# Two attentions between projections: group 0's maxima computed inside the projections' last products, store waits moved, slot 1 loaded before slot 2

**Profiler page.** How to read it: one execution, slowest core, us unless ns; L and a number is a source line. 1 busy time by engine, 2 the same in 40 slices (tenths; PEclk the granted TensorE clock), 3 DMA queues, 4 the chain that set the end, 5 groups by cost and what they waited for, 6 DMA issues and landing times. The chain is left out here.

```text
span 1852.8 us, 35252 instructions
## 1 busy us (share of the span) xinstructions
PE 1719.7 (93%) x14412; PEld 897.2 (48%) x14412; DVE 1366.7 (74%) x2495; ACT 983.8 (53%) x1167; POOL 123.5 (7%) x220
## 2 busy tenths in 40 slices
PE   6996899999999999999799998899999999999697
PEld 3553433333333333333247676555555555554486
DVE  3774899999999999998275532367787777875586
ACT  2432177777777777778311111026666666667310
POOL 3323000000000000000000000100000000002000
PEclk9997999999999999999899999969999999999799
DMA  7767704343333232330533147833545454532221
GB/s 210 221 184 214 99 8 78 68 65 62 65 54 53 53 56 53 54 53 28 154 94 111 43 119 216 170 62 56 107 76 87 75 89 73 91 71 61 85 89 68
DMA packets 117209, 170.45 MB, mean 92 GB/s; under 512 B 21000, under 2 KB 58264, under 8 KB 116760
## 3 DMA queue, kind: packets, MB, share of 16 engines
q1 hardware_dynamic: 115224, 162.89, 39.6%
q0 software_dynamic: 1824, 5.31, 1.6%
HBM read 103.13 MB, written 64.73 MB: 91 GB/s over the span
## 5 line engine op out<-in xcount | busy, mean ns | idle before, releaser
L515 DVE TENSOR_REDUCE a_mxp<-a_ps_m 128x1 f32<-128x512 f32 x1024 | 634.3, 685 | 45.8 <-PE a_ps_m L383 42.1
L498 ACT ACTIVATE a_p<-a_ps_s 128x1024 f32<-128x1024 f32 x512 | 522.4, 1025 | 167.9 <-PE a_ps_s L423 160.1
L515 DVE TENSOR_REDUCE b_mxp<-b_ps_m 128x1 f32<-128x512 f32 (+3 forms) x768 | 382.3, 552 | 111.2 <-PE b_ps_m L383 104.0
L498 ACT ACTIVATE b_p<-b_ps_s 128x1024 f32<-128x1024 f32 (+3 forms) x384 | 308.5, 811 | 220.0 <-PE b_ps_s L423 217.0
L383 PE MATMUL a_ps_m<-a_slot_qk 62*128 62x512 f32 x640 | 239.3, 451 | 0.8
L423 PE MATMUL a_ps_s<-a_slot_qk 64*128 64x512 f32 x640 | 233.2, 445 | 1.3
L442 PE MATMUL a_ps_o<-a_p,a_slot_v 128*32 128x256 f32 x2560 | 205.6, 390 | 10.0 <-ACT a_p L498 5.4
L423 PEld LDWEIGHTS a_ps_s<-a_slot_qk 64*128 64x128 f32 x640 | 96.3, 185 | 129.0 <-issue 122.7
L383 PE MATMUL a_ps_m<-slot_qk 62*128 62x512 f32 x384 | 142.5, 460 | 0.4
L423 PE MATMUL a_ps_s<-slot_qk 64*128 64x512 f32 x384 | 136.2, 454 | 6.1 <-DMA slot_qk<-a_cturned 5.4
L442 PE MATMUL a_ps_o<-a_p,slot_memory 128*32 128x256 f32 x1536 | 123.6, 391 | 7.3 <-ACT a_p L498 3.2
(11 more groups left out here) (166 smaller groups left out, 2429.8 us busy)
## 6 DMA issues: line engine op xcount, KB each, us to landing
va_groups<-w_o SPq DMA_DIRECT2D x16, 512.0 KB, 3.6
ka_parts<-pa_parts SPq DMA_DIRECT2D x16, 512.0 KB, 3.8
qa_parts<-pa_parts SPq DMA_DIRECT2D x32, 256.0 KB, 3.7
kb_parts<-slot_memory SPq DMA_DIRECT2D x16, 512.0 KB, 3.8
qb_parts<-slot_memory SPq DMA_DIRECT2D x32, 256.0 KB, 3.4
vb_groups<-w_proj SPq DMA_DIRECT2D x16, 512.0 KB, 3.2
a_slot_qk<-qa_parts SPq DMA_DIRECT2D x60, 128.0 KB, 4.5
a_slot_qk<-ka_parts SPq DMA_DIRECT2D x48, 128.0 KB, 6.6
```

What stands on the lines that cost most here:

```text
L498: act.activation(p_sb[:, (2 * u + pair) % NP, :, off:CHUNK], ps_s[:, 2 * pair:2 * pair + 2, off:CHUNK], ACT.Exp, scale=scale).then_inc(exp ...
L515: dve.tensor_reduce(to, from_, AX.X, ALU.max).then_inc(piece_taken, 1)
```

**Timings so far.**

| what | value |
|---|---|
| time, median of 2 | 1848.49 us (1843.02 to 1853.97) |
| profiled execution | 1854.56 us, its span 1852.8 us |
| TensorE | 1719.7 us busy (93%) |
| VectorE | 1366.7 us (74%) |
| ScalarE | 983.8 us (53%) |
| maxima pieces of a on VectorE (L515) | x1024, mean 685 ns |
| maxima pieces of b on VectorE (L515) | x768, mean 552 ns |
| DMA | 170.45 MB, mean 92 GB/s |

**Computes.**

```python
x = x + attn_a(layernorm(x))     # 32 heads of 16, rotary q and k, k and v from a latent of 64, softmax over all 1024 keys
x = x + ffn(layernorm(x))        # x @ W.T + bias + low-rank term, folded into one 512x512 weight
x = x + attn_b(layernorm(x))     # 32 heads of 16, biases, causal, alibi: softmax(q k / 16 + slope * (key - query))
x = x + ffn(layernorm(x))        # x is [2, 1024, 512] float32
```

**Change tried.** Both attentions get an `Early` object ahead of the projections. It holds the three PSUM banks of the maxima, which the projections' last products therefore leave alone (they take turns in the other five), and emits the first pieces of group 0 inside the blocks of the projections: 24 pieces in a, 48 (all) in b. In b each of the last twelve products of TensorE gets a pair of pieces ahead of its first and of its middle step; the shift of the first half is done there too. The blocks of projections no longer end with a wait for stores; SyncE, GpSimd and ScalarE wait for them at the start of the attention. SyncE sets and loads slot 1 wholly before slot 2, GpSimd loads slot 2's k when slot 1's has landed, the four first `keep_clock` products are gone, and `AHEAD` of b is 48 instead of 52. Group 0 of b has no pieces in its first two units. Slot 0 of a is loaded two shares at a time. In `Output` the reciprocals take the place of the denominators in memory.

```diff
-    AHEAD = PPU * (13 if causal else 11)
+    AHEAD = PPU * (12 if causal else 11)
+    SKIP = 2 if early.pieces == NPC else 0
+    before_unit_of_first = [0] * SKIP + [2 * round(NPC * sum(columns[SKIP:u]) / sum(columns[SKIP:]) / 2)
+                                         for u in range(SKIP, NU + 1)]
...
+    def early_shares(parts):
+        pairs = early.pieces // PAIR
+        return [PAIR * (pairs * n // parts) for n in range(parts + 1)]
+    def early_shift(sp):
+        if NPH + PPU <= early.pieces:
+            sync_maxima(sp)(0, 0, 0)
+    def early_tensor(pe):
+        ahead = tensor_maxima(pe)
+        def pieces_from(lo, hi):
+            if lo == 0:
+                first.wait_loaded(pe)
+                if causal:
+                    pe.wait_ge(masks_loaded, 16)
+            for i in range(lo, hi, PAIR):
+                ahead(0, 0, i, i + PAIR)
...
# attention, GpSimd
+                early.stores.wait(pool, B)
                 slots[1].load_k(pool, k_d, 1, alibi_d, first_loaded[0])
-            parts_of_maxima(0, 0)
+                if NPH > early.pieces:
+                    parts_of_maxima(0, 0)
+                pool.wait_ge(first_loaded[0], K_LOAD)
                 slots[2].load_k(pool, k_d, 2, alibi_d, first_loaded[1])
# attention, SyncE
-            for g in range(1, SLOTS):
-                slots[g].set_rows(sp, ones_d, zeros_d, rows_set)
-            for g in range(1, SLOTS):
-                slots[g].load_q(sp, q_d, g, qk_loaded[g])
-                slots[g].load_v(sp, v_d, g, v_loaded[g])
-            shift_rows(0, 0, 0)
+                early.stores.wait(sp, B)
+                for g in range(1, SLOTS):
+                    slots[g].set_rows(sp, ones_d, zeros_d, rows_set[g - 1])
+                    slots[g].load_q(sp, q_d, g, qk_loaded[g])
+                    slots[g].load_v(sp, v_d, g, v_loaded[g])
+                if NPH + PPU > early.pieces:
+                    shift_rows(0, 0, 0)
# attention, TensorE
-            for _ in range(4):
-                keep_clock(CHUNK)
-            for i in range(0, AHEAD, PAIR):
+                for i in range(early.pieces, AHEAD, PAIR):
                     ahead(0, 0, i, min(i + PAIR, AHEAD))
                     keep_clock(CHUNK // 2)
# attention, ScalarE
+                early.stores.wait(act, B)
...
 def split_products(pe, out, lhs, rhs, pieces, between=None):
     for n, (kc, a, b) in enumerate(steps):
+        if between and n in (0, len(steps) // 2):
+            between(int(n > 0))
         mm = pe.matmul(out, lhs[a](kc), rhs[b](kc), start=(n == 0), stop=(n == len(steps) - 1))
...
# project_a, TensorE, last chunk
+                if last:
+                    banks.wait_left(pe)
+                query(1, lambda half: maxima(0, half))
+                query(2, lambda half: maxima(1 + half, 2 + half))
+                maxima(3, 4)
                 rotated(KC)
                 rotated(KC + 1)
+                query(3, lambda half: maxima(4 + half, 5 + half))
+                maxima(6, 7)
                 rotated(KC + 2)
                 rotated(KC + 3)
+                maxima(7, early.pieces // PAIR)
# project_a, VectorE, last chunk
+                    if c == NC - 1 and i == KC:
+                        early_maxima(0, 4 * PAIR)
                     rope(c, i)
+                    if c == NC - 1 and i == KC + 1:
+                        early_maxima(4 * PAIR, 7 * PAIR)
...
+                    if c == NC - 1 and i == PT - 1:
+                        early_maxima(7 * PAIR, 8 * PAIR)
                 low(c * PT + PT - 1)
+            early_maxima(8 * PAIR, early.pieces)
# project_a, SyncE, end
-            for i in range(PARTS):
-                sp.wait_ge(parts_stored[i], stored_counts(NC * PT // PARTS))
-            for i in range(2):
-                sp.wait_ge(v_stored[i], 16 * (NC * TPC // 2))
             sp.wait_ge(late_loaded, 16 * (len(late) + 1))
-            first.wait_loaded(sp)
...
# build
+        early_a = Early(nc, ctx, "a", False, consts, first, ps_m, rows, Stores(nc, ctx, "a"), 24)
+        early_b = Early(nc, ctx, "b", True, consts, first_b, ps_m, rows, Stores(nc, ctx, "b"), 48)
```

More of the change, by code:

```diff
@@ L142, in wait_loaded, with __init__, attention_plan @@
         e.wait_ge(self.all_loaded, 16 * (PAIR * (len(Q_PARTS) + len(K_PARTS)) + 1 + own_rows))
-def attention(nc, tag, causal, scale, consts, q_d, k_d, v_d, o_d, z_d, alibi_d, ones_d, zeros_d, first, more, output, late, to_split):
+class Early:
+    def __init__(self, nc, ctx, tag, causal, consts, first, ps_m, rows, stores, pieces_early):
+        self.pieces, self.stores = pieces_early, stores
+        attention_plan(self, nc, ctx, tag, causal, consts, first, ps_m, rows)
+def attention_plan(early, nc, ctx, tag, causal, consts, first, ps_m, rows_of_maxima):
     units = [(qh, kt) for qh in range(2) for kt in range((4 * (qh + 1)) if causal else 8)]
@@ L554, in bank_plan, with sb, sem @@
-def bank_plan(tasks):
-    return {task: (n % BANKS, n // BANKS) for n, task in enumerate(tasks)}
+    def sb(name, shape, dt):
+        return ctx.enter_context(nc.sbuf_tensor(f"{tag}_{name}", shape, dt))
+    def sem(name):
+        return ctx.enter_context(nc.semaphore(f"{tag}_{name}"))
+    slots = [first]
+    mxp, negm, cparts, cturned = rows_of_maxima
+    if causal:
+        masks = sb("masks", [P, 2 * 2 * P + ROW_TILE], BF16)
+        mask_of_query = masks[:, 0:2 * P].rearrange("p (a n) -> p a n", a=2)
+        mask_of_key = masks[:, 2 * P:4 * P].rearrange("p (a n) -> p a n", a=2)
+        half_ident = masks[:, 4 * P:]
+        masks_loaded = sem("masks_loaded")
@@ new lines, in attention_plan, with pool_maxima, split, parts_of_maxima @@
+    rows_set = [sem(f"rows_set{j}") for j in range(1, SLOTS)]
+    qk_loaded = [sem(f"qk_loaded{j}") for j in range(SLOTS)]
+    first_loaded = [sem(f"first_loaded{j}") for j in range(1, SLOTS)]
+    piece_ready = sem("piece_ready")
+    piece_taken = sem("piece_taken")
+    filled = sem("filled")
+    negated = sem("negated")
+    high_ready = sem("high_ready")
+    parts_ready = sem("parts_ready")
+    shift_loaded = sem("shift_loaded")
+    def pool_maxima(pool):
+        def split(columns):
+            return columns.rearrange("p (e n) -> p e n", e=PAIR)
+        def parts_of_maxima(g, qh):
+            pool.wait_ge(negated, g * 2 + (qh + 1))
+            if (g, qh) != (0, 0):
+                before = turned_item(g, 0) if qh else turned_item(g - 1, 1)
+                pool.wait_ge(piece_taken, before + 1)
+            pool.tensor_copy(cparts[:, :, 0, :], split(negm[:, :])).then_inc(high_ready, 1)
+            pool.wait_ge(high_ready, g * 2 + (qh + 1))
+            pool.tensor_tensor(cparts[:, :, 1, :], split(negm[:, :]), cparts[:, :, 0, :].bitcast(F32),
+                               ALU.subtract).then_inc(parts_ready, 1)
+        return parts_of_maxima
@@ new lines, in sync_maxima, with shift_rows @@
+    def sync_maxima(sp):
+        def shift_rows(g, j, qh):
+            sp.wait_ge(piece_taken, turned_item(g, qh) + 1)
+            for tile in range(PAIR):
+                row, n = ROW_TILE * tile + crow, TURNED // PAIR
+                sp.dma_start(slots[j].q[row:row + SHIFT_ROWS, qh, :, :].rearrange("w n t -> w (n t)").rearrange(
+                                 "w (n t) -> w n t", t=P).bitcast(F32),
+                             cturned[tile * n:(tile + 1) * n, :]).then_inc(shift_loaded, 16)
+        return shift_rows
@@ new lines, in loads, with mask_adder, add_mask, tensor_maxima @@
+    def loads(g):
+        return g // SLOTS + (1 if g % SLOTS else 0)
+    def mask_adder(pe):
+        def add_mask(to, mask, row):
+            tile = slice(row, row + ROW_TILE)
+            for half in range(2):
+                pe.matmul(to[:, half * ROW_TILE:(half + 1) * ROW_TILE], mask[tile, half, :], half_ident[tile, :],
+                          start=(half == 0), stop=False, skip_group_check=True)
+        return add_mask
+    def tensor_maxima(pe):
+        add_mask = mask_adder(pe)
+        def maxima(g, j, i):
+            pair, e, qt, half, keys = pieces[i]
+            if i == 0:
+                if j:
+                    pe.wait_ge(rows_set[j - 1], SETS)
+                    pe.wait_ge(first_loaded[j - 1], K_LOAD)
+                wait_past(pe, qk_loaded[j], loads(g) * LOAD - (K_LOAD if j else 0))
+            wait_past(pe, piece_taken, item(g, i) + (1 - MXB))
+            row = ROW_TILE * e
+            q = slots[j].q[row:row + crow, qt // 4, pair, qt % 4 * P:(qt % 4 + 1) * P]
+            k = slots[j].k[row:row + crow, pair, half * CHUNK:half * CHUNK + keys]
+            diagonal = causal and half == qt // 4
+            if diagonal:
+                add_mask(ps_m[:, bank_of(g, i), keys - P:keys], mask_of_query, row)
+            pe.matmul(ps_m[:, bank_of(g, i), 0:keys], q, k, start=not diagonal, stop=True,
+                      skip_group_check=diagonal).then_inc(piece_ready, 1)
+        def turn_maxima(g, qh):
```

(162 more changed lines are left out.)

523 lines of the change are left out of this document (217 added, 306 removed).

**Estimate beforehand.** The prediction took slot loads at full DMA to bound both openings. It summed 3 us gained in the second attention, 1 lost in the first and 2 to 3 before the attentions to about 4 us less, 1844 us; range 1824 to 1858.

**After the run.** The edit cost 1.1% of the run time.

| what | before | after |
|---|---|---|
| time, median | 1852.79 us (10 runs, 1840.57 to 1859.13) | 1870.32 us (11 runs, 1865.27 to 1881.51) |
| ratio after / before | | 1.011, 95% interval 1.0081 to 1.0139 |
| profiled execution, and its span | 1854.56 us, 1852.8 us | 1862.51 us, 1860.7 us |

The kernel became 1.1% slower. The two profiled executions differ by 7.9 us and the medians by 17.5 us: the profiled execution of the changed kernel is faster than each of its timed runs, so the trace shows the smaller part of the loss. What follows reads that part; the rest is taken up with the experiments.

What follows compares the result with a forecast made beforehand.

Steps and rivals of the forecast that it cites:

- Both openings are bound by the slot loads, and the write of the maxima is queued behind slot 2's: Start of both attentions: about 37 us of full DMA sets the start at least as much as the pieces do.
- First attention, loads about 2 us later, first exponential at 221 us, 1 us lost: First attention's opening: 24 of 44 pieces leave, yet the shift stays behind both slots' loads; nothing gained, perhaps 1 us lost.
- A pair with its masks takes TensorE 0.45 us, so 24 pairs add 11 us to the last twelve products: End of the second projections: all 48 pieces go into products where TensorE is already busy 32.8 of 33 us, adding 11 us.
- Loads of the second attention start near 1195 us, unit 4 at about 1233 us, 7 us gained: Second attention's opening: loads start near 1195 instead of 1184 us, unit 4 at about 1233 instead of 1240; 7 us gained.
- Less some 15 pieces still to be done, 4 us: Second attention: some 15 pieces still to be done take 4 us off the 7 us gained there.
- 2 to 3 us gained from keep-clock products and barrier waits that are gone: Ahead of the attentions: keep-clock products and barrier waits fall away, gaining 2 to 3 us.
- The rival, TensorE left at the half clock in both first steps, 1858 us: Both first steps: long idle stretches leave TensorE at half clock, products stretch by more than 11 us; no chance of its own.
- The other way, both openings shortened by 15 to 18 us if the write is not held, 1815 us: Both openings: shifts not held behind slot 2 shorten each by 15 to 18 us, giving 1815 us; no chance of its own.

**Why the prediction was wrong.**

The prediction was 1844 us in a range of 1824 to 1858 us, a gain of 4 us; the kernel took 1870 us, 1.1% more than before.

Some words first. The opening of an attention is its start, up to the first scores of a half of the queries. A piece is one TensorE product with the VectorE reduction that takes its maxima. Slots 1 and 2 are the SBUF buffers into which the next two groups of heads are loaded during the opening. The write is the one by which SyncE puts the maxima into a slot (two DMAs of 8 KB); the scores of each half of the queries wait for theirs.

**The main cause.** Moving 72 maxima pieces out of the two openings did not shorten these, because the scores there wait for the write of the maxima, and SyncE issues that write behind the loads of slot 2. The first exponential of the first attention came 35.8 to 39.1 us after the loads began in all three kernels that had the early pieces and this order. And the pieces, now between the projections' products, made the loads begin 7.6 us later in the first attention (187.9 against 180.3 us) and 17.4 us later in the second (1202.1 against 1184.7 us). With that write issued ahead of slot 2's loads, which then wait for it, and nothing else changed, the kernel took 1835.78 us, 0.9908 of the time before instead of 1.011. The first attention in the profiled executions of seven kernels (us):

| kernel | loads begin | first exponential | difference | TensorE's wait for the write |
|---|---|---|---|---|
| before | 180.31 | 220.60 | 40.29 | 5.4 |
| few early pieces | 180.85 | 219.80 | 38.95 | none |
| few early pieces, write ahead of slot 2 | 180.51 | 219.44 | 38.93 | none |
| early pieces in the first attention alone | 187.41 | 226.47 | 39.06 | 18.5 |
| changed | 187.92 | 223.75 | 35.83 | 15.3 |
| changed, TensorE kept busy | 187.39 | 223.98 | 36.59 | 2.7 |
| changed, write ahead of slot 2 | 187.16 | 210.10 | 22.94 | 2.4 |

In the two kernels with few early pieces it was the pieces that ended this opening, at the half clock, and not the write.

Step by step:

- *Both openings are bound by the slot loads, and the write of the maxima is queued behind slot 2's.* Right for the changed kernel, and in both attentions: the waits for that write were 15.3 and 13.2 us, and 2.4 and 3.4 us once it was issued first. The Trainium skill ("DMA: Bandwidth & Descriptors", section "Queues, rings and completion order") says that on each DMA engine a queue's descriptors are consumed in ring order. The traces agree with that rule: the first attention's write was issued at 199.5 and 198.7 us in the two kernels, and the exponential that needs it came 24.3 us later behind two slots and 11.4 us later behind one. They do not prove it the cause, as the DMA engines also had less to carry when slot 2's loads came behind the write.
- *First attention, loads about 2 us later, first exponential at 221 us, 1 us lost.* This step failed: the loads came 7.6 us later and not 2. VectorE's last part of the projections came at 182.0 us and not 173.8 us, 8.2 us later: it reduces eight pieces ahead of its fifth rotation, which moved from 160.4 to 168.3 us, and eight more before its last parts. The first exponential was 3.2 us later (223.75 us) and the attention's last one 3.8 us (899.6 against 895.8 us). The size of that loss is uncertain, since another execution of the same opening ended at 226.47 us. With early pieces left in this attention alone the kernel measured 1.0032 of the time before, and with hardly any early pieces 0.9996. (24 pieces of 0.6 us are 14.4 us and not 15; no term of the sum uses it.)
- *A pair with its masks takes TensorE 0.45 us, so 24 pairs add 11 us to the last twelve products.* Too small, by a quarter of what it measured: the second projections' last product came 18.2 us later, of which 3.8 us came from the first attention, so the 24 pairs took 14.4 us, 0.60 us each. (From the first attention's last exponential to that product were 283.7 us before, 298.0 us in the changed kernel, and 283.0 us with early pieces in the first attention alone.)
- *Loads of the second attention start near 1195 us, unit 4 at about 1233 us, 7 us gained.* This is the step that turned the sign. (Unit 4 is where the second half of the queries begins.) The loads started at 1202.1 us: 3.8 us carried over from the first attention and 3.4 us more for the pairs. From there the order was as forecast and the times longer: unit 2, in the middle of the first half, waited for slot 1 (15.7 us) and had its first exponential 22.3 us after the loads began, where slot 1 was forecast at 19; unit 4 came 41.8 us after, where 38 was forecast, at 1243.9 us, against 1240.7 us before. The 7 us of gain were 3.2 us of loss.
- *Less some 15 pieces still to be done, 4 us.* Right in size: group 1's first values product was 7.1 us later than before, 3.9 us more than unit 4 was.
- *2 to 3 us gained from keep-clock products and barrier waits that are gone.* Not seen: with those changes kept and only two early pieces in each attention the ratio was 0.9996 (0.9969 to 1.0023), which leaves room for 2 to 3 us but does not show them, and the loads began at 180.85 us (180.31 before) and 1183.2 us (1184.7). Without the four products TensorE ran that kernel's first opening (185 to 215 us) at a granted clock of 0.50.
- *The rival, TensorE left at the half clock in both first steps, 1858 us.* The half clock was there (0.50 from 1244 to 1256 us), but it had been there before as well (0.50 from 1230 to 1250 us), and products put into the idle stretches raised it to 0.78 to 0.91 without moving the first exponentials: 1.0083 (1.0046 to 1.012). The Trainium skill ("TensorE: Matmul & The Clock Gate", section "Part 1: The HAM clock gate") says that the gate follows how busy TensorE has been. The traces agree in part: 0.50 in the idle stretch and 0.78 when it was filled, but also 0.50 from 1230 to 1250 us before, with TensorE busy 20.0 of 20 us, where the measurement goes against it. While TensorE waits for DMA its clock sets nothing; the kernel with the idle stretches filled was 1.7 us ahead at the end of the first attention, and its span was 0.5 us shorter.
- *The other way, both openings shortened by 15 to 18 us if the write is not held, 1815 us.* The condition was named rightly; with it met the kernel measured 1835.78 us, as the wait for slot 1 (13.6 us) and the longer projections stay: the first attention's first exponential came 10.5 us earlier than before (210.10 us), and the second half's in the second attention 23.8 us earlier (1216.90 us), 10.6 us of which it had from the first attention.

**What stays open.** The profiled executions account for 7.9 us of the 17.5 us between the medians. The changed kernel's timed runs spread from 1865 to 1882 us, with a granted clock of 0.953 in the fastest and 0.942 in the slowest, while the profiled one stands at 1862.5 us and 0.953. Leaving out the early pieces takes the whole difference away, so it belongs to them, but no trace shows where the other 10 us lie. Open too is what the write moved ahead would give in the kernel before, where TensorE waited 5.4 and 1.8 us for it: in the kernels with few early pieces, where the move gave nothing (0.9996 to 0.9993), the half clock had taken the write's place.

**What to carry to other kernels.**

When work leaves a stretch, ask first what ends that stretch. If it is a chain of transfers, the work that left gains nothing, and wherever it goes it must not delay the start of those transfers. A small write that the next stage waits for belongs ahead of bulk loads that nobody needs yet; here that was worth nothing measurable while the work in front of it took as long (ratio 0.9993 with few early pieces, the first opening at the half clock), and showed when the work was gone (0.9908 with the early pieces).

**What the runs showed of the hardware.**

- A write of two times 8 KB behind two slots of loads in the same queue was followed by the exponential that needs it 24.3 us after its issue, behind one slot 11.4 us.
- Loads of 128 KB in six transfers for each of q and k, v and fixed rows kept the DMA share at 0.95 to 1.01 while moving only 141 to 160 GB/s, where the transfers from 175 to 180 us in the kernel before moved 232 GB/s at a share of 0.75. A full DMA share is not the same as a high rate.
- The kernel with hardly any early pieces ran its first opening (185 to 215 us) at a granted clock of 0.50 with TensorE busy 30.0 of 30 us; the kernel before, whose opening begins with four unused products of 512 columns, ran it at 0.98. Their first exponentials were 0.8 us apart (219.8 and 220.6 us), as TensorE before waited 5.4 us for the write.
- Two executions of the same opening (the changed kernel, and the one with early pieces in the first attention alone) took 35.8 and 39.1 us from the first load to the first exponential.
